# The 16 by 16 base solve as two 8 by 8 solves side by side and a corner by two products

### Which function is being tuned?

```python
M = -jnp.tril(jnp.einsum('bhnik,bhnjk->bhnij', k_beta, k) * decay, k=-1)
eye = jnp.eye(CHUNK, dtype=jnp.float32)
T = solve_triangular(eye - M, jnp.broadcast_to(eye, M.shape), lower=True)
v_new = jnp.einsum('bhnij,bhnjd->bhnid', T, v_beta)
```

### What was edited?

Rows 1 to 7 are solved for the two 8 by 8 diagonal blocks in one instruction each. The block beside them is then made by two products of 8 by 8 by 8, each a 512-element multiplication and a reduction on VectorE. In the loop over heads one product stands ahead of the third residual update and one behind it; in the expert slots the solve takes 9 slots and not 15. Where the results are stored and when SyncE issues their DMAs is not edited.

```diff
-        Tprod = piece(9, 1)
+        row_prod = piece(9, 1)[:, 64:256]
+        corner = piece(9, 1)[:, 0:64].rearrange("p (c x) -> p c x", x=8)
+        corner_prod = piece(10, 2).rearrange("p (c x j) -> p c x j", x=8, j=8)
...
+        def two_of_8(at):
+            return front[:, at * 256:at * 256 + 272].rearrange("p (g x) -> p g x", g=2)[:, :, 0:128]\
+                .rearrange("p g (c j) -> p g c j", j=SB)[:, :, :, 0:8]
+
+        P8, M8 = two_of_8(8), two_of_8(7)
...
                 for i in range(a, z):
-                    prod = Tprod[:, 0:i * i].rearrange("p (c j) -> p c j", j=i)
-                    after_own(tt(prod, Pb[:, 0:i, 0:i], blkT[:, i, 0:i].unsqueeze(1).broadcast_to([P, i, i]), ALU.mult))
-                    after_own(dve.tensor_reduce(Pb[:, 0:i, i], prod, AX.X, ALU.add))
+                    prod = row_prod[:, 0:2 * i * i].rearrange("p (g c j) -> p g c j", g=2, j=i)
+                    after_own(tt(prod, P8[:, :, 0:i, 0:i], M8[:, :, i, 0:i].unsqueeze(2).broadcast_to([P, 2, i, i]), ALU.mult))
+                    after_own(dve.tensor_reduce(P8[:, :, 0:i, i], prod, AX.X, ALU.add))
+
+            def solve_corner(part):
+
+                if part == 0:
+                    after_own(tt(corner_prod, Pb[:, 0:8, 0:8].unsqueeze(2).broadcast_to([P, 8, 8, 8]),
+                                 blkT[:, 8:16, 0:8].unsqueeze(1).broadcast_to([P, 8, 8, 8]), ALU.mult))
+                    after_own(dve.tensor_reduce(corner, corner_prod, AX.X, ALU.add))
+                else:
+                    after_own(tt(corner_prod, corner.unsqueeze(2).broadcast_to([P, 8, 8, 8]),
+                                 Pb[:, 8:16, 8:16].rearrange("p x y -> p y x").unsqueeze(1).broadcast_to([P, 8, 8, 8]), ALU.mult))
+                    after_own(dve.tensor_reduce(Pb[:, 0:8, 8:16], corner_prod, AX.X, ALU.add))
...
-                if SOLVE <= s < SOLVE + SB - 1:
+                if SOLVE <= s < SOLVE + 7:
                     solve_rows(s - SOLVE + 1, s - SOLVE + 2)
-                if s == SOLVE + SB - 1:
+                if SOLVE + 7 <= s < SOLVE + 9:
+                    solve_corner(s - SOLVE - 7)
+                if s == SOLVE + 9:
                     solve_end()
...
                 if middle:
-                    solve_rows(8, 12 if ahead else 10)
+                    solve_corner(0)
                 if scan:
                     for b in range(B):
                         residuals(h, 3, b)
                 if middle:
-                    solve_rows(12 if ahead else 10, SB)
+                    solve_corner(1)
                     solve_end()
```

### What does the profiler show before the change?

The page is one execution under the profiler, slowest core; times in us unless marked ns, Lnnn a source line. Parts: engine busy times, 40 slices in busy tenths (PEclk is TensorE's granted clock), DMA queues, the critical chain, the costliest instruction groups (busy, mean ns, idle before and its releaser), DMA issues.

```text
span 1528.7 us, 29091 instructions
## 1 busy us (share of the span) xinstructions
PE 1489.5 (97%) x10826; PEld 1043.2 (68%) x10826; DVE 1088.8 (71%) x2403; ACT 818.9 (54%) x1744; POOL 451.1 (30%) x295
## 2 busy tenths in 40 slices
PE   6999999999999999899999999999999999999988
PEld 4666666766666776667767767667667667667667
DVE  5364535474466344688888888988988988988876
ACT  3444445344423343765665665665665666666652
POOL 1000000006015001542642642642641641641621
PEclk9999999999999999999999999999999999999999
DMA  4343533123144434324424334334334334334321
GB/s 137 100 152 97 158 124 111 56 70 114 60 131 125 125 109 127 100 68 121 102 70 120 92 80 120 91 82 120 91 82 116 92 85 115 89 89 115 76 47 35
DMA packets 235850, 152.60 MB, mean 100 GB/s; under 512 B 162176, under 2 KB 205184, under 8 KB 235712
## 3 DMA queue, kind: packets, MB, share of 16 engines
q1 hardware_dynamic: 232640, 142.35, 34.3%
q0 software_dynamic: 3072, 8.39, 1.9%
HBM read 102.72 MB, written 43.78 MB: 96 GB/s over the span
## 4 chain that ended last, share of the span: by engine, by line
PE 78%; DVE 14%; issue 3%; ACT 1%; DMA 1%; POOL 1%; SPq 0%; POOLq 0%; DVEq 0%; ACTq 0%
PE ps L844 7%; PE ps L605 7%; PE ps L865 6%; PE ps L700 5%; PE ps L630 4%; PE ps L1106 4%; PE ps L734 4%; DVE cv L1988 4%; PE ps L772 4%; PE ps L620 3%; PE ps L782 3%; PE ps L886 3%; PE ps L919 3%; DVE total L2114 3%; PE ps L1129 3%
## 5 line engine op out<-in xcount | busy, mean ns | idle before, releaser
L2411 POOL TENSOR_TENSOR qg<-qT,Ebc 128x1024 f32<-128x1024 f32 x32 | 74.7, 2357 | 284.1 <-PE ps L919 266.1
L1977 DVE SCALAR_TENSOR_TENSOR cv<-ps,cw,cv 128x1022 f32<-128x1022 f32 (+2 forms) x96 | 122.7, 1279 | 19.0 <-ACT cv L1392 15.0
L1988 DVE SCALAR_TENSOR_TENSOR cv<-ps,cw,cv 128x1022 f32<-128x1022 f32 (+2 forms) x96 | 122.6, 1277 | 4.6 <-ACT cv L1424 2.2
L1459 ACT ACTIVATE vs<-ps 128x256 f32<-128x256 f32 x128 | 49.1, 384 | 142.9 <-PE ps L886 138.6
L982 PE MATMUL ps<-wout,xT 128*128 128x256 f32 x480 | 120.3, 393 | 1.3 <-DVE total L2114 1.3
L865 PE MATMUL ps<-xnT,gz 128*128 128x512 f32 x256 | 120.2, 593 | 0.8 <-DVE cv L1977 0.6
L605 PE MATMUL ps<-xrT,cv 128*128 128x512 f32 x256 | 117.8, 593 | 1.1 <-ACT xrT L1289 0.8
L1352 ACT ACTIVATE we<-ps,bias 128x128 f32<-128x128 f32 (+3 forms) x128 | 65.8, 526 | 98.2 <-DVE bias L1797 98.2
L844 PE MATMUL ps<-xnT,gv 128*128 128x512 f32 x256 | 117.6, 603 | 0.5
L2114 DVE SCALAR_TENSOR_TENSOR total<-ps,rr,total 128x256 f32<-128x256 f32 x240 | 110.3, 480 | 6.5 <-PE ps L982 1.3
L1793 DVE TENSOR_TENSOR ps<-ps,causal_neg 128x128 f32<-128x128 f32 x128 | 37.4, 292 | 105.3 <-PE ps L630 105.3
(11 more groups left out here) (266 smaller groups left out, 3495.7 us busy)
## 6 DMA issues: line engine op xcount, KB each, us to landing
xs_dram<-zeros SPq DMA_DIRECT2D x16, 1024.0 KB, 7.6
dec<-grow_dram SPq DMA_DIRECT2D x32, 512.0 KB, 4.8
Ebc<-erow_dram SPq DMA_DIRECT2D x32, 512.0 KB, 5.0
cv<-in_wqk SPq DMA_DIRECT2D x16, 512.0 KB, 3.6
keys_dram<-T64c SPq DMA_DIRECT2D x15, 512.0 KB, 3.4
sz<-keys_dram SPq DMA_DIRECT2D x60, 128.0 KB, 3.1
xn<-xs_dram SPq DMA_DIRECT2D x47, 128.0 KB, 2.1
ys_dram<-yg SPq DMA_DIRECT2D x47, 128.0 KB, 2.0
```

The lines of the kernel that those rows point to most:

```text
L1977: ins = stt(row, pair(bank)[:, :, 0:S - k], cw[:, f, i, TAPS - 1 - k:TAPS - k], row, ALU.mult, ALU.add)
L1988: ins = stt(row, pair(bank)[:, :, 0:S - k], cw[:, n, 2 + r, TAPS - 1 - k:TAPS - k], row, ALU.mult, ALU.add)
```

### What were the times without the change?

| | |
|---|---|
| median of 3 runs | 1530.38 us (1529.04 to 1531.96) |
| profiled execution, its time | 1530.5 us |
| profiled execution, its span | 1528.7 us |
| TensorE (PE) busy | 1489.5 us, 97% |
| VectorE (DVE) busy | 1088.8 us, 71% |
| ScalarE (ACT) busy | 818.9 us, 54% |
| GpSimd (POOL) busy | 451.1 us, 30% |
| chain that ended last | PE 78%, DVE 14%, issue 3% |

### What did the forecast say?

TensorE was taken to bound the kernel where the change acts. From 1530.4 us, 0 for ordinary heads and 1.6 us gained in the last preparing head gave 1528.8; predicted 1528.7 us, range 1525.8 to 1531.0.

### What happened to the run time?

| | before | after |
|---|---|---|
| median of 20 runs | 1530.87 us (1528.76 to 1533.21) | 1528.41 us (1527.21 to 1531.26) |
| span of the profiled execution | 1528.7 us | 1526.5 us |
| TensorE busy | 1489.5 us | 1488.6 us |
| VectorE busy | 1088.8 us | 1066.8 us |

(The two medians differ by 2.46 us, the spans of the profiled executions by 2.2.) VectorE lost 22.0 us of work; a tenth of that arrived at the end.

A forecast was written before the change was run, and what follows sets the result against it.

The forecast's parts named there:

- the main term: Last head that prepares another: T64c can start 1.6 us earlier, not the 2.8 us by which the solve shortens.
- ScalarE's eviction of PT: Last preparing head: transposes also need its first quarter, ending near 1481.35 us, which limits the gain to 1.6 us.
- Ordinary passes: Ordinary heads: none of VectorE's saving lies on the path, it only lengthens the wait for ScalarE; counted 0.
- a way to the other side: Doubled early rows cost 0.15 us in each of 15 heads, longer corner instructions 0.3 in the slots; ending at 1531.4 us.
- VectorE's saving: Solve on VectorE: about 2.1 us less a head, 34 us over 16 heads.
- corner visit: Two replace rows 8 to 15 of a solve; each a 128x512 product and a reduction, estimated at 1.44 us.

### Why was the prediction right, and what it missed?

Forecast were 1528.7 us, 1.6 us off the time of before, and most likely no change above 0.2%. Measured were 1528.41 us in the median and a ratio of 0.9986, 2.1 us. The time lies in the range, and the main term was right. Two terms were missing from the sum and partly offset each other. That the two times lie as close as 0.3 us is in part luck: the forecast started from 1530.4 us, where 20 runs of the kernel before gave 1530.87.

**The cause of the gain: the round trip of the base blocks in the last pass that prepares a head.** The blocks that VectorE solves go through memory and come back in PT; ScalarE copies TensorE's results into PT too (its eviction), and VectorE then transposes PT into T64c, which TensorE needs. In this pass the solve's end set when the blocks were back, and TensorE had waited for T64c for 1.65 us. The forecast took 1.6 us for this, and not the 2.8 us by which the solve was to be shorter, since ScalarE's eviction of PT would be the next to bind. Both halves hold. The transposes start 0.40 us behind the start of that eviction and not 2.03, which is 1.63 us, while the solve itself ended 2.5 us earlier (its last copy starts 1.48 us ahead of the value projections, where it started 1.01 us behind them). With both corner products left out of this pass the load of PT came 1.86 us earlier still, and the time from VectorE's last scaling of the values to the end of the kernel was 84.88 us, as against 84.87. With the new solve in this pass alone the kernel took 1528.18 us against 1531.23, a ratio of 0.9981 (0.9972 to 0.999), and with it everywhere else, and not here, 1532.79 us, a ratio of 1.0005 (0.9995 to 1.0015). So the whole gain comes from this pass.

**Ordinary passes: no gain, as forecast.** VectorE's idle time behind the solve grew from 0.73 to 2.64 us in the head looked at, ended by the same instruction of ScalarE, which brings the convolution's input; over the run the idle time ahead of these convolutions grew from 19.0 to 45.4 us. With the solve left out of all 14 ordinary passes VectorE worked 79.4 us less, and these passes became 1.11 us shorter.

**Missed: the clock.** The sum had no term for it. From VectorE's last scaling to the end the changed kernel took 3.08 us less. Of that, 1.62 us is won by the time TensorE begins the output products behind the transposes. The other 1.46 us is won in the next 9 us, and there the granted clock differs: before, it fell to 0.50 for 3.4 us, about 7 us after TensorE's wait of 1.65 us had ended and behind a second wait of 1.33, and 32 matmuls with T64c took 1.69 us; after, it did not fall, and they took 1.15. The two profiled kernels with the row-by-row solve in this pass show such a fall there, the four with the new solve there, whole or without its corner, show none. In the timed runs the mean granted clock reached 0.997 in none of 35 runs of the kernel before and none of 12 with the new solve everywhere but here. It did in 13 of 20 runs of the changed kernel, in 10 of 11 with the new solve here alone, in 6 of 11 with the corner left out here, and in 8 of 10 with no solve in the ordinary passes. One fall of 3.4 us to half is 0.0011 of this mean. Falls elsewhere come in some runs of every kernel: four runs of the changed kernel had a mean of 0.994 and took 1531.0 to 1531.3 us. That the wait brings the fall is argued from this company; no run changed the wait alone. What a fall costs varies. With the new solve everywhere but here the time from the last scaling to the end was 86.92 us, so 2.05 above the changed kernel's, with 1.5 us of wait for T64c; the fall is left with some 0.5 us. It came there about 1 us behind that wait, and in place of the waits of 1.03 and 0.23 us that the changed kernel has at this point. The Trainium skill ("TensorE: Matmul & The Clock Gate", section "What's actually happening") says that a monitor sets the clock gate by how busy the array has been recently. These traces agree so far as they go: both falls stood behind TensorE's wait for T64c, and none came there without it.

**Missed: the early rows.** Rows 1 to 5 with doubled elements took 2.55 us and not 2.43. The forecast named them as a way to the other side and counted them as 0. In the profiled executions the ordinary passes took 0.63 us more in the changed kernel, in three steps of 0.10, 0.29 and 0.23 us. The longer rows are 0.12 us of the second and 0.10 of the third. The rest came ahead of the rows, with transfers that landed later: VectorE waited 1.77 us for gathered expert rows and not 1.60, and 0.37 us for the blocks from memory and not 0.16. Why these came later was not tested. The ordinary passes took 0.42 us more than before in the kernel without the corner in the last pass, 0.16 more with the new solve everywhere but there, and 0.08 more with the old solve in all of them. So the longer rows are seen to cost 0.2 us, and the whole difference of 0.2 to 0.6 us is not settled, with one profile of each kernel. In the expert slots an instruction of VectorE came 0.18 us late behind a corner product and was back in step two slots later, so nothing was lost there: the changed kernel's profile was 0.15 us behind at 477 us, ahead of the solve's slots, and 0.13 us behind at 599.

**Mis-sized: VectorE's saving.** Each corner visit was put at 1.44 us. The second takes 1.72 us of work (a product of 1.03, a reduction of 0.69), the first 1.37. The forecast had 2.1 us less a head; the trace has 1.9 with the gaps between instructions (5.34 less 1.40 and 1.78 for the visits and 0.3 for the longer rows 1 to 7). That is some 30 us over 16 heads and not 34, and of busy time alone, without the gaps, 22.0 us. It moved nothing, as VectorE is not the limit, and in the last pass ScalarE's eviction bound first.

### What carries over to other kernels?

Where one engine is busy for 99 of 100 us, look for a shorter task of another engine first where the busy one runs out of work to fill its waits. Here that was one pass of sixteen, the last that prepares a head, which has fewer projections. In such a place ask what binds next before counting the gain: the solve ended 2.5 us earlier and brought 1.6, and taking away still more work brought nothing. Closing a wait of TensorE may pay twice, since the granted clock may fall behind it (here 1.6 us and 1.5, the second argued). An early step that gets longer can cost elsewhere, even where the whole task gets shorter.

### What did the runs show of the hardware?

Two products of the same size differ in time (groups of VectorE instructions by line and form in the changed kernel: busy time, mean ns of one, idle time before):

```profile
L2164 DVE TENSOR_TENSOR front<-front 128x512 f32<-128x512 f32 x16 | 16.4, 1025 | 0.0
...
L2160 DVE TENSOR_TENSOR front<-front 128x512 f32<-128x512 f32 x16 | 10.9, 682 | 0.0
```

The first corner product (L2160) reads both factors along neighbouring elements. The second (L2164) reads one of them turned, so that each element lies 16 elements from the last, and takes 343 ns more (1025 less 682), 0.67 ns for each of 512 elements. No run changed the order of reading alone, so this cause is argued. The Trainium skill ("Vector Engine (DVE) Microarchitecture Reference", section 5.2) says that a port streams at its full rate only over runs of at least two neighbouring 4-byte words that start on an 8-byte boundary. For unsigned integers it lists 1.73 ns for each column where one source hops 4 KiB at every element, and 1.05 ns where all are contiguous. That difference is 0.68 ns; here, in float32 and with hops of only 64 bytes, it is 0.67, so the trace agrees in size.
